# Parts of q and k written to the scratch once, and stacks read block by block

**Profile.** How to read it: one execution, slowest core, us unless ns; L and a number is a source line. 1 busy time by engine, 2 the same in 40 slices (tenths; PEclk the granted TensorE clock), 3 DMA queues, 4 the chain that set the end, 5 groups by cost and what they waited for, 6 DMA issues and landing times.

```text
span 565.5 us, 14373 instructions
## 1 busy us (share of the span) xinstructions
PE 451.2 (80%) x6260; PEld 380.9 (67%) x6260; DVE 313.0 (55%) x599; ACT 295.0 (52%) x528; POOL 198.4 (35%) x198
## 2 busy tenths in 40 slices
PE   3759365869899969896989879986989679979790
PEld 2546365648678857784778767865779569869690
DVE  3657545742597249643875259613964384446421
ACT  3352433463575647574567437645666553634622
POOL 1331203330244425261437134431426121524615
PEclk9988658765999879997999779987999798979896
DMA  7699791992157546782678166742669160150061
GB/s 263 184 278 325 259 260 46 233 297 65 38 180 205 143 124 172 218 197 77 148 229 222 38 185 203 203 121 64 163 223 222 50 140 2 41 148 2 19 131 37
DMA packets 55135, 87.02 MB, mean 154 GB/s; under 512 B 4128, under 2 KB 46240, under 8 KB 52000
## 3 DMA queue, kind: packets, MB, share of 16 engines
q1 hardware_dynamic: 54064, 85.93, 55.0%
q10 hardware_dynamic: 1008, 0.18, 0.2%
HBM read 56.47 MB, written 29.62 MB: 152 GB/s over the span
## 4 chain that ended last, share of the span: by engine, by line
PE 43%; DVE 30%; ACT 15%; issue 5%; POOL 4%; DMA 2%; ACTq 1%; POOLq 0%; SPq 0%; DVEq 0%
PE gb L448 27%; PE lg L524 7%; DVE nmax L868 6%; PE lg L500 4%; DVE whole L863 3%; DVE gT_lo L940 3%; ACT pT L702 3%; DVE hT_lo L858 3%; DVE hn L926 3%; ACT xo L715 2%; DMA vec<-scr 2%; PE tb L437 2%; DVE stat L833 2%; ACT v L726 2%; DVE xo L935 2%
## 5 line engine op out<-in xcount | busy, mean ns | idle before, releaser
L940 DVE TENSOR_TENSOR gT_lo<-whole,gT_hi 128x512 fp32r<-128x512 f32 x64 | 46.8, 746 | 84.7 <-ACT whole L739 84.5
L1123 POOL TENSOR_TENSOR hS<-hS,mod_all 128x512 f32<-128x512 f32 x32 | 32.9, 1048 | 136.4 <-DVE hS L851 136.4
L448 PE MATMUL gb<-hT_hi,W_hi 128*128 128x512 f32 x128 | 60.0, 469 | 24.5 <-DVE oT_lo L911 17.8
L448 PE MATMUL gb<-W_hi,gT_hi 128*128 128x256 f32 x256 | 75.2, 294 | 3.9 <-DVE whole L863 3.9
L734 ACT ACTIVATE gT_hi<-gb,b1T 128x512 fp32r<-128x512 f32 x64 | 44.0, 688 | 62.2 <-PE gb L448 60.1
L448 PE MATMUL gb<-W_hi,gT_lo 128*128 128x256 f32 x256 | 72.7, 284 | 0.7 <-issue 0.7
L448 PE MATMUL gb<-W_lo,gT_hi 128*128 128x256 f32 x256 | 72.6, 284 | 0.0
L448 PE MATMUL gb<-hT_lo,W_hi 128*128 128x512 f32 x128 | 56.5, 441 | 1.9 <-issue 1.9
L1109 POOL TENSOR_TENSOR whole<-whole,parts 128x512 bf16<-128x512 f32 x32 | 36.9, 1165 | 58.9 <-ACT parts L675 58.9
L448 PE MATMUL gb<-hT_hi,W_lo 128*128 128x512 f32 x128 | 55.9, 437 | 0.0
L448 PEld LDWEIGHTS gb<-W_hi,gT_hi 128*128 128x128 f32 x256 | 49.0, 192 | 5.5 <-DVE whole L863 4.5
(11 more groups left out here) (133 smaller groups left out, 1092.1 us busy)
## 6 DMA issues: line engine op xcount, KB each, us to landing
qst<-scr_q SPq DMA_DIRECT2D x16, 768.0 KB, 8.2
kst<-scr_k SPq DMA_DIRECT2D x16, 768.0 KB, 10.2
vec<-scr SPq DMA_DIRECT2D x16, 768.0 KB, 9.7
scr_q<-parts SPq DMA_DIRECT2D x16, 384.0 KB, 2.9
scr_k<-parts SPq DMA_DIRECT2D x16, 384.0 KB, 3.3
x_in<-in_x SPq DMA_DIRECT2D x8, 512.0 KB, 4.2
scr_q<-parts SPq DMA_DIRECT2D x16, 256.0 KB, 3.8
scr_k<-parts SPq DMA_DIRECT2D x16, 256.0 KB, 2.8
```

What stands on the lines that cost most here:

```text
L448: last = mm(dst, stationary(a, k), moving(b, k), start=(k == 0 and n == 0), stop=(k == chunks - 1 and n == len(pairs) - 1))
L940: v.tensor_tensor(gT[1][:, j, :], whole[:, j % SLOTS, :], gT[0][:, j, :], ALU.subtract).then_inc(g_ready, 1)
L1123: g.tensor_tensor(rows, rows, mod_all[:, tile, (0 if kind == 1 else 4) + c, :].unsqueeze(2) .broadcast_to([P, NB, SEQ]), ALU.add).then_inc ...
```

**Old kernel.**

| what | value |
| --- | --- |
| time, median of 3 runs | 562.36 us (560.04 to 562.67) |
| profiled execution's own time | 567.34 us |
| its span | 565.5 us |
| TensorE (PE) busy | 451.2 us, 80% |
| VectorE (DVE) busy | 313.0 us, 55% |
| ScalarE (ACT) busy | 295.0 us, 52% |
| GpSimd (POOL) busy | 198.4 us, 35% |
| bytes moved by DMA | 87.02 MB in 55135 packets |
| q1 packets, share of 16 engines' span | 55.0% |
| granted TensorE clock, mean | 0.874 |

**Task.**

```
h = _modulate(_ln(x), shift_msa, scale_msa)
qkv = x @ W_qkv + b_qkv                        # inside _attn, x is h
qkv = qkv.reshape(B, N, 3, HEADS, HEAD_DIM)    # HEADS = 16, HEAD_DIM = 16
q, k, v = (qkv[:, :, 0], qkv[:, :, 1], qkv[:, :, 2])
logits = jnp.einsum('bnhd,bmhd->bhnm', q, k) * scale
attn = jax.nn.softmax(logits, axis=-1)
out = jnp.einsum('bhnm,bmhd->bnhd', attn, v).reshape(B, N, C)
return out @ W_proj + b_proj
...
x = x + gate_msa[:, None, :] * _attn(h, W_qkv, b_qkv, W_proj, b_proj)
h = _modulate(_ln(x), shift_mlp, scale_mlp)
h = jax.nn.gelu(h @ W_fc1 + b_fc1, approximate=True) @ W_fc2 + b_fc2
x = x + gate_mlp[:, None, :] * h
```

**Modification.** Each part of q and of k is written to the scratch once (3 slots of the scratch in place of 6 blocks with copies). Each of the 6 blocks of a stack is then read by a transfer of its own from the slot that its part lies in: 12 reads for each half in place of 2. The number of writes stays at 6 for each half. The waits count accordingly.

```diff
-        scr_qk = [[nc.dram_tensor(f"scr_{n}{c}", (NPR, P, TOK), BF16, kind="Internal").ap() for n in "qk"]
+        scr_qk = [[nc.dram_tensor(f"scr_{n}{c}", (3, P, TOK), BF16, kind="Internal").ap() for n in "qk"]
                   for c in range(KC)]
...
             def write_parts(c, tile):
-                wait(sp, stacks_in[c], tile * 32)
+                wait(sp, stacks_in[c], tile * 2 * NPR * 16)
                 for a, made in enumerate((high_ready, mid_ready, parts_ready)):
-                    for n, of in enumerate((Q_PART, K_PART)):
+                    for n in range(2):
                         k = 2 * c + n
-                        blocks = [r for r in range(NPR) if of[r] == a]
-                        step = blocks[1] - blocks[0] if len(blocks) > 1 else 1
                         src = third(k) if a == 2 else parts[:, k, a, :]
                         sp.wait_ge(made, tile * 4 + k + 1)
-                        sp.dma_start(scr_qk[c][n][blocks[0]:blocks[-1] + 1:step].rearrange("r q n -> q r n"),
-                                     src.unsqueeze(1).broadcast_to([P, len(blocks), TOK])).then_inc(parts_out[c], 16)
+                        sp.dma_start(scr_qk[c][n][a], src).then_inc(parts_out[c], 16)
...
                 heads = slice(c * HEADS // KC, (c + 1) * HEADS // KC)
-                for n, stack in enumerate((qst, kst)):
-                    sp.dma_start(stack[0:ST, heads, :],
-                                 scr_qk[c][n].rearrange("r (d h) n -> (r d) (h n)", d=HD)).then_inc(stacks_in[c], 16)
+                for r in range(NPR):
+                    for n, (stack, of) in enumerate(((qst, Q_PART), (kst, K_PART))):
+                        sp.dma_start(stack[r * HD:(r + 1) * HD, heads, :],
+                                     scr_qk[c][n][of[r]].rearrange("(d h) n -> d (h n)", d=HD)).then_inc(stacks_in[c], 16)
...
-                    pe.wait_ge(stacks_in[c], (tile + 1) * 32)
+                    pe.wait_ge(stacks_in[c], (tile + 1) * 2 * NPR * 16)
```

**Effect.** Change in run time: +12.4%.

The changed kernel takes 631.38 us in the median of 4 runs (628.05 to 637.07); the kernel before, on the same chip, 562.51 us (560.04 to 564.07). The ratio is 1.124, with a 95% interval of 1.114 to 1.133: slower by about 69 us.

What follows compares the result with a forecast made beforehand. The path was taken as 43% TensorE, 30% VectorE and 15% ScalarE, with DMA at 2%. With 0 us saved and 0 us added on it, the forecast was 562.2 us, range 558.0 to 567.0 us.

Steps and rivals of the forecast that it cites:

- the sum on the path is 0 us saved and 0 us added: On the path that sets the time, halved writes save 0 us and 10 more reads per half add 0 us.
- the stacks have over 30 us of slack: In a turn, stacks land by about 251 us; their first reader starts at 282.5 us, over 30 us of slack.
- The other side: Reads into 16 partitions at a third speed delay logits, near 650 us; half as bad, about 6 us; slower 0.17.
- halving the bytes written saves nothing on the path: Writes of copies to the scratch: written bytes fall to half, but that DMA traffic ends no wait on the path.
- SyncE's issuing: SyncE's queue: the second half's 10 more reads add 4.3 us, absorbed by the 8.5 us before its next transfer.

**Why the prediction was wrong.**

- **The main cause.** The kernel got 69 us slower because each read of the stacks now lands in 16 neighbouring partitions: such reads are slow, and while they fill the DMA engines TensorE's next instructions come late. They ran at 118 GB/s where the reads into 96 partitions had run at 235 GB/s, with all DMA engines occupied in both; the reads of one turn of the loop took some 26 us in place of 14. With the same transfers put into every sixth partition, and nothing else altered, a read landed in 2.6 us in place of 11 us and the kernel took 543.86 us in place of 631.38. The Trainium skill ("SBUF — State Buffer", section "Door 1: The DMA port swizzle") says that the partitions of a transfer decide how many of SBUF's 16 ports it reaches, and has 4 ports and 104 GB/s, measured at 1 MiB, for partitions 0 to 15; the 118 GB/s here, with many reads of 128 KB queued, lie close to that.
- **How slow reads became lost time.** For 48.9 us in place of 8.3 us TensorE stood still in the products of the attention with v, between products with no wait between them; after one such stop, of 7.55 us, it came back at half its clock (0.50 in place of 1.00). When the reads for the second half of the heads were moved behind those products, it stood still there for 9.9 us and the kernel took 573.44 us; when at most four slow reads were under way, 8.0 us and 570.77 us. That what comes late is the DMA of TensorE's own instructions is read from the trace: ten of its eleven stops of over 0.4 us lie multiples of 256 instructions apart, and each ended 1.2 to 2.0 us after one of the 49 instruction packets had landed. No run changed the instructions themselves, and it stays open whether such a packet waits in a queue or for an engine with time free. The Trainium skill ("Runtime: NRT & Kernel Launch", section "Instruction fetch mechanics") has instructions refilled by DMA in blocks of 16 KiB, 256 instructions, and calls the cost of crossing a block mostly hidden. The trace agrees on the block (packets of 16.3 KB), and differs on the cost: one crossing took 7.55 us with the DMA engines full, and the measurement decides.
- **The step that failed** is "the sum on the path is 0 us saved and 0 us added". It asked only when the stacks are needed, and took the reader of a transfer for the only one whom a slow transfer can hurt. In its place the runs showed 40.6 us more of TensorE standing still in the products with v, 8.8 us more before the large products, and 14.0 us more for the same products. The argument that the stacks have over 30 us of slack held: with reads at half the rate they were in time from the second turn on, and were waited for only once, 5.6 us in the first turn. The chain of waits before the change already held 5% of "issue", time in which an engine waits for nothing that the profile shows, and the prediction left it unread.
- **The other side**, that a read into 16 partitions is slow and the logits wait for their stacks, had the right start and the wrong end. At half the rate, which is what the reads came to, it priced that wait at about 6 us in the first turn; the wait was 5.6 us, but the loss was more than ten times that, by way of the instructions. A chance of 0.17 for slower and a range up to 567.0 us were too tight for a transfer shape of which the prediction had no measured row.
- **The writes.** That halving the bytes written saves nothing on the path fits the runs: with reads into every sixth partition the kernel took 546.77 us with the copies still written and 543.86 us without, and the ratios to the kernel before, 0.966 and 0.964, don't differ beyond their intervals.
- **SyncE's issuing** was bounded at 4.3 us more for the reads of the second half of the heads, absorbed by a wait of SyncE's that follows. The bound was too low: in the changed kernel these reads were issued over 7.4 us (262.70 to 270.10 us) in place of 0.8, as two of them held the queue for 1.1 and 1.7 us. The wait still absorbed it: the next load of x went out 13.9 us after the first read, in both kernels. With reads into every sixth partition, each holding the queue for 0.59 us, it went out 17.2 us after, and that kernel was the fastest of all; so the issuing is not the loss.

**What to carry to other kernels.**

A transfer's cost depends on which partitions it touches, not only on its bytes and rows: before cutting one transfer into blocks, ask where each block lands, and spread its rows when the order along the partitions is free, as it is along a contraction. A DMA whose own reader has slack can still hold up an engine that takes no data from it, because the engine's instructions may come the same way; look for "issue" idle time at a fixed spacing of instructions, above all where many short instructions run. Reads spread over the partitions, and issued only about as fast as they land, made a kernel faster than few large reads of the same bytes (546.77 us beside 565.38 us for the kernel before on that chip), with little of that idle time left.

**What the runs showed of the hardware.**

- The same 128 KB read landed in 11 us into 16 neighbouring partitions and in 2.6 us into every sixth one. Packets of 8 KB filled all 16 DMA engines at 118 GB/s in the first case.
- "Issue" stops were a cost of the kernel before as well: 13.9 us of TensorE's idle time at two lines. With reads into every sixth partition 2.0 us of them were left, the mean granted clock was 0.894 in place of 0.874, TensorE's busy time for the same 6260 products 440.0 us in place of 451.2 us, and the whole kernel 20 us faster than before.
- In the six longest stops of the changed kernel, of 6.5 to 10.4 us, an instruction packet of 16.3 KB began some 4 to 7 us after TensorE had stopped, took 1.3 to 1.9 us, and TensorE went on 1.2 to 2.0 us after it had landed.
